# New m inside the assignment's last chunk, and a readout whose first chunk goes cluster group by cluster group

### What is the reference?

```python
def _L1_conv_ref(x, m):                       # m: 1024 x 512
    xf = jnp.transpose(x, (0, 2, 3, 1)).reshape(-1, c)      # 8192 tokens
    score = _l2norm(xf) @ _l2norm(m).T
    idx = jnp.argmax(score, axis=1)
    counts = jax.ops.segment_sum(jnp.ones(xf.shape[0], dtype=xf.dtype), idx, num_segments=k)
    esum = jax.ops.segment_sum(xf, idx, num_segments=k)
    emean = esum / (counts[:, None] + EPS_MEAN)
    new_m = m * MOVING_AVG_RATE + emean * (1.0 - MOVING_AVG_RATE)
    soft = jax.nn.softmax(score, axis=1)
    out = soft @ new_m
...
x = x + _L1_conv_ref(_gn(x), L1_conv_m)
```

### What was edited?

- Within `assign`'s last chunk: m is scaled by RATE before the last adds; the counts are multiplied with ones after the sums of group 2; after the add of group 3 VectorE makes the shares and the new m of groups 0 to 3, and from then on each add is followed by the new m of its group.
- The first softmax chunk is loaded back into its buffer while `assign` still runs. That buffer is now kept from `assign` into `readout`, which no longer has one of its own.
- In `readout` the splits of the new m and of the first softmax chunk are made in turn, one of 512 columns each, and the first chunk's matmuls go group by group (k outside, m inside) as these come. Chunk 1 is taken out of the loops; the first loads of GpSimd no longer wait on one another.

```diff
--- before.py
+++ after.py
@@ -1416,7 +1416,11 @@
         sc_ps = w.ps("sc_ps", [P, 2, KM])
         tr_ps = w.ps("tr_ps", [P, 2, T])
         sum_ps = w.ps("sum_ps", [P, 2, T])
-
+        share = w.sb("share", [P, KK])
+        ones = w.sb("ones", [P, 1])
+
+        s_step = w.sem("new_m_step")
+        s_cnt = w.sem("counts_done")
         s_x = keep.x_loaded
         s_v = w.sem("v_done")
         s_vh = w.sem("v_hi_done")
@@ -1486,9 +1490,10 @@
             for u in range(2):
                 sp.sem_inc(st_e[u], 16)
             chunks(sp, main)
+            sp.wait_ge(st_e[0], 16 * NG // 2 + 16)
+            sp.dma_start(et[:, 0], d.soft[0]).then_inc(keep.e_loaded, 16)
             store(NG - 1, 1)
-            for u in range(2):
-                sp.wait_ge(st_e[u], 16 * NG // 2 + 16)
+            sp.wait_ge(st_e[1], 16 * NG // 2 + 16)
 
         @block.gpsimd
         def _(pool):
@@ -1632,6 +1637,15 @@
                     elif not first:
                         turn_exp(g - 1, TT - 1, g)
 
+            def count_all():
+                pe.wait_ge(s_step, 1)
+                pe.wait_ge(s_ct, TT * NG + TT + 1)
+                pe.wait_ge(s_et, 2 * TT * NG + 2 * TT)
+                for k in range(KK):
+                    last = nc.tensor.matmul(tr_ps[:, 0, k:k + 1], keep.count[:, k * P:(k + 1) * P], ones[:],
+                                            start=True, stop=True)
+                last.then_inc(s_cnt, 1)
+
             pe.sem_inc(s_vt, TT)
             pe.sem_inc(s_tt, 2 * TT)
             pe.sem_inc(s_sc, 1)
@@ -1641,6 +1655,8 @@
                 sums(NG - 1, 1, k)
                 if k == 0:
                     turn_exp(NG - 1, TT - 1)
+                if k == 2:
+                    count_all()
 
         @block.vector
         def _(dve):
@@ -1710,11 +1726,33 @@
                             add(g - 1, k)
                 softmax(g, TT - 1)
 
+            def shares():
+                dve.wait_ge(s_cnt, 1)
+                nc.vector.tensor_scalar(share[:], tr_ps[:, 0, 0:KK], MEAN_EPS, None, ALU.add).then_inc(s_step, 1)
+                dve.wait_ge(s_step, 3)
+                nc.vector.reciprocal(share[:], share[:]).then_inc(s_step, 1)
+                dve.wait_ge(s_step, 4)
+                nc.vector.tensor_scalar(share[:], share[:], 1.0 - RATE, None, ALU.mult).then_inc(s_step, 1)
+                dve.wait_ge(s_step, 5)
+
+            def new_m(k):
+                dve.wait_ge(s_ad, KK * (NG - 1) + k + 1 + 2)
+                nc.vector.scalar_tensor_tensor(keep.m[:, k, :], keep.sums[:, k, :], share[:, k:k + 1], keep.m[:, k, :],
+                                               ALU.mult, ALU.add).then_inc(s_step, 1)
+
             split(0)
             chunks(dve, main)
+            nc.vector.memset(ones[:], 1.0).then_inc(s_step, 1)
+            nc.vector.tensor_scalar(keep.m[:], keep.m[:], RATE, None, ALU.mult).then_inc(s_step, 1)
             for k in range(KK):
                 add(NG - 1, k)
-            dve.wait_ge(s_ad, KK * NG + 2)
+                if k == 3:
+                    shares()
+                    for before in range(3):
+                        new_m(before)
+                if k >= 3:
+                    new_m(k)
+            dve.wait_ge(s_step, KK + 5)
 
 
 def readout(nc, keep, d):
@@ -1722,19 +1760,13 @@
     with ExitStack() as ctx:
         w = Place(nc, ctx, "ro")
         nm = [w.sb("nm_hi", [P, KK, DIM], F32R), w.sb("nm_lo", [P, KK, DIM], F32R)]
-        share = w.sb("share", [P, KK])
-        ones = w.sb("ones", [P, 1])
-        et = w.sb("et", [P, 2, KK, T])
+        et = keep.et
         ep = [w.sb("e_hi", [P, 2, KK, T], F32R), w.sb("e_lo", [P, 2, KK, T], F32R)]
         x1 = w.sb("x1", [P, 2, KC, T])
         o_ps = w.ps("o_ps", [P, 2, KC, T])
 
-        s_step = w.sem("step")
-        s_one = w.sem("ones_set")
-        s_cnt = w.sem("counts_done")
-        s_nm = w.sem("new_m_done")
-        s_nh = w.sem("new_m_hi")
-        s_nl = w.sem("new_m_lo")
+        s_nh = w.sem("new_m_and_first_e_hi")
+        s_nl = w.sem("new_m_and_first_e_lo")
         s_e = [w.sem(f"softmax_loaded{i}") for i in range(2)]
         s_x = [w.sem(f"x1_loaded{i}") for i in range(2)]
         s_eh = w.sem("e_hi_done")
@@ -1747,7 +1779,8 @@
 
         def chunks(eng, body):
 
-            with eng.Fori(0, NG // 2) as i:
+            body(1, 1, 0)
+            with eng.Fori(1, NG // 2) as i:
                 for u in range(2):
                     body(2 * i + u, u, i)
 
@@ -1759,7 +1792,13 @@
                 pool.wait_ge(s_st[u], 16 * i + 16)
                 pool.dma_start(x1[:, u], d.x1[g]).then_inc(s_x[u], 16)
 
-            chunks(pool, body)
+            pool.dma_start(x1[:, 0], d.x1[0]).then_inc(s_x[0], 16)
+            pool.dma_start(et[:, 1], d.soft[1]).then_inc(s_e[1], 16)
+            pool.dma_start(x1[:, 1], d.x1[1]).then_inc(s_x[1], 16)
+            pool.wait_ge(s_nl, 2 * KK)
+            with pool.Fori(1, NG // 2) as i:
+                for u in range(2):
+                    body(2 * i + u, u, i)
 
         @block.sync
         def _(sp):
@@ -1776,12 +1815,14 @@
 
         @block.scalar
         def _(act):
+            act.sem_inc(s_eh, 1)
+            act.wait_ge(keep.e_loaded, 16)
             for k in range(KK):
-                act.wait_ge(s_nm, k + 1)
                 nc.scalar.activation(nm[0][:, k, :], keep.m[:, k, :], ACT.Copy).then_inc(s_nh, 1)
+                nc.scalar.activation(ep[0][:, 0, k, :], et[:, 0, k, :], ACT.Copy).then_inc(s_nh, 1)
 
             def body(g, u, i):
-                act.wait_ge(s_e[u], 16 * i + 16)
+                act.wait_ge(s_e[u], 16 * i + 16 * u)
                 act.wait_ge(s_o, KC * g + KC)
                 nc.scalar.activation(ep[0][:, u], et[:, u], ACT.Copy).then_inc(s_eh, 1)
 
@@ -1790,12 +1831,6 @@
         @block.tensor
         def _(pe):
             pe.sem_inc(s_o, 2 * KC)
-            pe.wait_ge(s_one, 1)
-            for k in range(KK):
-                last = nc.tensor.matmul(o_ps[:, 0, 0, k:k + 1], keep.count[:, k * P:(k + 1) * P], ones[:],
-                                        start=True, stop=True)
-            last.then_inc(s_cnt, 1)
-            pe.wait_ge(s_nl, KK)
 
             def body(g, u, i):
                 pe.wait_ge(s_eh, g + 1)
@@ -1807,27 +1842,25 @@
                                             [t[:, u, k, :] for t in ep], k == 0, k == KK - 1)
                     last.then_inc(s_o, 1)
 
+            for k in range(KK):
+                pe.wait_ge(s_nl, 2 * k + 2)
+                for m in range(KC):
+                    last = split_matmul(nc, o_ps[:, 0, m, :], [t[:, k, m * P:(m + 1) * P] for t in nm],
+                                        [t[:, 0, k, :] for t in ep], k == 0, k == KK - 1)
+                    if k == KK - 1:
+                        last.then_inc(s_o, 1)
             chunks(pe, body)
 
         @block.vector
         def _(dve):
             dve.sem_inc(s_r, 2 * KC)
-            dve.sem_inc(s_el, 2)
-            nc.vector.memset(ones[:], 1.0).then_inc(s_one, 1)
-            nc.vector.tensor_scalar(keep.m[:], keep.m[:], RATE, None, ALU.mult).then_inc(s_step, 1)
-            dve.wait_ge(s_cnt, 1)
-            nc.vector.tensor_scalar(share[:], o_ps[:, 0, 0, 0:KK], MEAN_EPS, None, ALU.add).then_inc(s_step, 1)
-            dve.wait_ge(s_step, 2)
-            nc.vector.reciprocal(share[:], share[:]).then_inc(s_step, 1)
-            dve.wait_ge(s_step, 3)
-            nc.vector.tensor_scalar(share[:], share[:], 1.0 - RATE, None, ALU.mult).then_inc(s_step, 1)
-            dve.wait_ge(s_step, 4)
+            dve.sem_inc(s_el, 3)
             for k in range(KK):
-                nc.vector.scalar_tensor_tensor(keep.m[:, k, :], keep.sums[:, k, :], share[:, k:k + 1], keep.m[:, k, :],
-                                               ALU.mult, ALU.add).then_inc(s_nm, 1)
-            for k in range(KK):
-                dve.wait_ge(s_nh, k + 1)
+                dve.wait_ge(s_nh, 2 * k + 1)
                 nc.vector.tensor_tensor(nm[1][:, k, :], keep.m[:, k, :], nm[0][:, k, :].bitcast(F32),
+                                        ALU.subtract).then_inc(s_nl, 1)
+                dve.wait_ge(s_nh, 2 * k + 2)
+                nc.vector.tensor_tensor(ep[1][:, 0, k, :], et[:, 0, k, :], ep[0][:, 0, k, :].bitcast(F32),
                                         ALU.subtract).then_inc(s_nl, 1)
 
             def split(g, u):
@@ -1840,7 +1873,6 @@
                     dve.wait_ge(s_o, KC * g + m + 1 + 2 * KC)
                     nc.vector.tensor_tensor(x1[:, u, m, :], x1[:, u, m, :], o_ps[:, u, m, :], ALU.add).then_inc(s_r, 1)
 
-            split(0, 0)
             with dve.Fori(0, NG // 2 - 1) as i:
                 for u in range(2):
                     split(2 * i + u + 1, 1 - u)
@@ -1894,11 +1926,12 @@
                 keep.m = w.sb("m", [P, KK, DIM])
                 keep.sums = w.sb("sums", [P, KK, DIM])
                 keep.count = w.sb("count", [P, KM])
```

(3 more changed lines are left out.)

### What does the profiler show before the change?

The page is one execution under the profiler, slowest core; times in us unless marked ns, Lnnn a source line. Parts: engine busy times, 40 slices in busy tenths (PEclk is TensorE's granted clock), DMA queues, the critical chain, the costliest instruction groups (busy, mean ns, idle before and its releaser), DMA issues. The chain is left out here.

```text
span 4901.3 us, 120019 instructions
## 1 busy us (share of the span) xinstructions
PE 4639.4 (95%) x47164; PEld 2944.2 (60%) x47164; DVE 4118.8 (84%) x4354; ACT 2973.6 (61%) x6011; POOL 3376.0 (69%) x1680
## 2 busy tenths in 40 slices
PE   6999899995899999999999999999998899999999
PEld 5666666663455555555555555555554688887787
DVE  7888888877999999999999999999997667676332
ACT  2666666665777777767777777777764445453111
POOL 0667677775999999999999999999997222222000
PEclk9999999997999999999999999999999999999999
DMA  4444443334323332333233323332332111111453
GB/s 167 146 152 159 164 151 135 140 143 153 94 77 97 97 97 79 96 97 97 79 97 97 98 80 97 96 98 80 98 96 79 50 67 78 78 77 80 187 204 137
DMA packets 195578, 538.37 MB, mean 110 GB/s; under 512 B 15904, under 2 KB 15920, under 8 KB 186016
## 3 DMA queue, kind: packets, MB, share of 16 engines
q1 hardware_dynamic: 190000, 480.31, 29.7%
q0 software_dynamic: 5104, 51.35, 2.6%
HBM read 329.22 MB, written 202.38 MB: 108 GB/s over the span
## 5 line engine op out<-in xcount | busy, mean ns | idle before, releaser
L1047 POOL TENSOR_TENSOR sc_hc<-sc_hc,sc_c_rep 128x1024 f32<-128x1024 f32 x1024 | 2396.6, 2367 | 184.3 <-ACT sc_state L1060 182.0
L1248 DVE TENSOR_TENSOR_SCAN sc_hc<-l_m,sc_state,sc_ring 128x512 f32<-128x512 f32 x2048 | 2429.8, 1257 | 25.4 <-PE sc_ring L1171 17.6
L1092 ACT ACTIVATE l_m<-l1s_v,l_neg_a 128x512 f32<-128x512 f32 x2048 | 1351.9, 707 | 1.0 <-DMA l1s_v<-spill 1.0
L1171 PEld LDWEIGHTS sc_ring<-sc_diag,l1s_iota 64*64 64x64 f32 x32768 | 889.0, 133 | 699.5 <-issue 699.3
L1171 PE MATMUL sc_ring<-sc_diag,l1s_iota 64*64 64x128 f32 x32768 | 1102.3, 275 | 8.1 <-DVE sc_hc L1248 5.8
L1181 PE MATMUL sc_y_ps<-sc_hc,sc_fold 128*64 128x512 f32 x4096 | 997.4, 608 | 29.3 <-POOL sc_hc L1047 24.8
L1060 ACT ACTIVATE sc_state<-sc_hc 128x2 f32<-128x2 f32 x1024 | 206.0, 201 | 639.6 <-DVE sc_hc L1248 639.6
L923 PE MATMUL sc_o_ps<-l1s_et,l_sums 128*128 128x512 f32 x1024 | 557.5, 631 | 11.8 <-ACT l_count L913 11.8
L1503 POOL TENSOR_TENSOR l_count<-l_count,as_oh 128x1024 f32<-128x1024 f32 x64 | 182.4, 2850 | 507.0 <-DVE as_oh L1686 507.0
L1181 PEld LDWEIGHTS sc_y_ps<-sc_hc,sc_fold 128*64 128x64 f32 x4096 | 249.9, 136 | 414.6 <-issue 378.4
L71 PE MATMUL fr_mm<-fr_xn_hi,l0f_w_in_hi 128*128 128x512 f32 x1024 | 436.9, 427 | 27.0 <-DVE fr_delta L708 11.8
(11 more groups left out here) (186 smaller groups left out, 6539.4 us busy)
## 6 DMA issues: line engine op xcount, KB each, us to landing
sc_duz<-spill SPq DMA_DIRECT2D x128, 768.0 KB, 5.9
l1s_v<-spill SPq DMA_DIRECT2D x256, 256.0 KB, 4.0
spill<-fr_z SPq DMA_DIRECT2D x64, 512.0 KB, 2.8
spill<-fr_u SPq DMA_DIRECT2D x32, 1024.0 KB, 9.9
spill<-fr_du SPq DMA_DIRECT2D x32, 1024.0 KB, 4.3
spill<-fr_delta SPq DMA_DIRECT2D x32, 1024.0 KB, 6.4
sc_c_rep<-bc SPq DMA_DIRECT2D x128, 256.0 KB, 4.3
soft<-l1s_et SPq DMA_DIRECT2D x16, 2048.0 KB, 6.2
```

The lines of the kernel that those rows point to most:

```text
L1047: nc.gpsimd.tensor_tensor(hc[:, p], hc[:, p], c_rep[:, 2 * q:2 * q + 2, :], ALU.mult).then_inc(s_hp, 1)
L1092: nc.scalar.activation(da[:, p % 4, r, :], delta[:, i % 2, p % 2, :], ACT.Exp, scale=keep.neg_a[:, c:c + 1]).then_inc(s_da, 1)
L1171: done = nc.tensor.matmul(to[:, :, k::4], dut[rows, i % 2, k, HALF * h:HALF * h + HALF], diag[rows, u, 4 * q + c:4 * q + 4:2, k, :], start ...
L1248: nc.vector.tensor_tensor_scan(hc[:, p, r, :], da[:, p % 4, r, :], ring[:, SLOT[at], r::2], state[:, i, 2 * p + r:2 * p + r + 1], ALU.mult ...
```

### How long did it take before?

| what | value |
|---|---|
| time, median of 3 runs | 4900.57 us (4899.47 to 4906.98) |
| profiled execution: its own time / span of the trace | 4903.02 us / 4901.3 us |
| TensorE matmul busy | 4639.4 us (95%) |
| VectorE, ScalarE, GpSimd busy | 4118.8, 2973.6, 3376.0 us |
| mean granted TensorE clock | 0.982 |
| chain that ended last, by engine | PE 7%; the other 93% is not followed |

### What happened to the run time?

Change in run time: -0.33%.

The changed kernel took 4889.11 us, median of 13 runs (4877.88 to 4897.21), beside 4901.48 us for the kernel before, median of 13 (4895.25 to 4907.62). The ratio is 0.9967 with a 95% interval of 0.9958 to 0.9977: 0.33% faster, which on the 4900.57 us known ahead is 16.2 us (11.3 to 20.6), or 4884.4 us (4880.0 to 4889.3).

The account below looks back on a forecast made before the run. The prediction took TensorE, nearly idle between assignment and readout, as what everything waits for: 19.7 us less 8.7 to 7.3 of new work gains 11.0 to 12.4 us, giving 4889.2 us, range 4886.6 to 4892.4.

Parts of the forecast that it names:

- the chain between the last sum and it: Between assignment's last cluster sum and the first readout matmul: 19.7 us of waiting, to be cut by 11.0 to 12.4 us.
- New work on the chain: From assignment's end to the first readout matmul: work put in place of the 19.7 us, 7.3 to 8.7 us.
- Counts between two sums: Assignment's last chunk, TensorE: the counts add at most 2.8 us, less if quicker in a stream already going.
- The fifth add held back by 3.3 us: Assignment's last chunk: VectorE's shares and four new m at k == 3 delay this add; about 1.1 us stays.
- Last add and last new m 1.4, into the block 0.9, first slices 2.1: Assignment's end to the first readout matmul group: three stretches of the new chain, in us, slices overlapped on ScalarE and VectorE.
- a readout chunk costs it the same 96 matmul passes before and after: Readout, TensorE: the matmul work per chunk is unchanged, so the change gains nothing there.
- The 0.43 spacing at the start stays as it was: Start of the readout: the slow matmul spacing, 0.43 us against 0.23, is the same after the change.
- the strongest way to the other side: Readout's first chunk wholly at the lower clock: 19 us, some 2 paid already, ending at about 4907 us.

### Why was the prediction right in its main mechanism and wrong in its size?

The forecast was 4889.2 us, 4886.6 to 4892.4, by a gain of 11.4 us. The ratio gives 16.2 us (11.3 to 20.6), 4884.4 us, below that range. The interval of the ratio, 4880.0 to 4889.3 us, just reaches the forecast, and the median of 13 runs, 4889.11, lies on it; that is luck, as the traces show 14.77 us gained behind the last common point, where the range ended at 14.0. 3.45 us of them come from a step that the forecast had wrong. Without it the traced gain would be 11.3 us, close to the forecast's 11.4, but as 12.41 less 1.1 that the lower clock took and the forecast had left out.

**The main cause of the gain, right.** The forecast said that the first readout matmul would come 11.0 to 12.4 us sooner, since the chain between the last sum and it is cut. It came 12.41 us sooner (35.67 us after the start of the last softmax scaling of the assignment before, 23.26 after), at the upper edge. That is the main cause of the gain: 12.41 of the 14.77 us that the two traces show behind that point. New work on the chain was put at 7.3 to 8.7 us and measured 7.28 (3.21 by which the last add came later, and 4.07 behind it):

- Counts between two sums, "at most 2.8 us": 1.84 us busy, where they had taken 2.78 at the start of the old readout. The forecast guessed that a stream already going would make them quicker; it was the clock, 1.00 granted here and 0.66 there (2.78 x 0.66 = 1.83).
- The fifth add held back by 3.3 us, 1.1 us left of it on TensorE: it came 2.0 us late (3.90 us after the fourth, in place of 1.87), as 3.3 is the length of VectorE's work ahead of it and part of that fell where VectorE had been idle; TensorE waited once, 1.03 us. So the result of this step was right and its working only in part.
- Last add and last new m 1.4, into the block 0.9, first slices 2.1, together 4.4 us: 4.07 us from last add to first matmul.

**Which part carries it.** The parts don't add up; each frees what another hides. With the new m moved and the early load, but the old whole-chunk order kept, the first matmul came 2.0 us sooner than in the kernel before: ScalarE's and VectorE's splits, until then hidden behind new m, stood on the chain. With the group-by-group order and the early load alone it came 8.5 us sooner. All together give 12.41, more than the 10.5 of the two, though both of these had the early load. And with everything but the early load it came only 3.2 us sooner, as the 2 MB take 9.29 us.

**The step that failed: "a readout chunk costs it the same 96 matmul passes before and after".** By this the forecast put the gain of the readout's TensorE work at nothing, with no reason beside the count of passes. The count is the same, their spacing is not. A chunk took 21.97 us before and 21.76 after, 228.9 and 226.7 ns a matmul, some 3.4 us over the readout. The cause is neither the new order nor the loops: the old kernel with its two small tiles put behind the large ones, and nothing else, had the period 21.76 and was 3.49 us shorter from first matmul to end (358.85 to 355.36); the changed kernel with 64 unused bytes ahead of e_hi had 21.97 and was 3.40 us longer (356.49 to 359.89). With x1, the tile of the residual, alone moved by 64 bytes it stayed 21.76. So the address of the split softmax, the operand that streams through TensorE in each of these matmuls (the moving operand), does it. That tiles moved could be seen in the diff: `share`, `ones` and `et` leave the readout. The forecast did not look at addresses at all.

**"The 0.43 spacing at the start stays as it was": wrong by 1.1 us.** At the granted clock of 0.51, the lower level (1.2 GHz), the readout began for 3.4 us before and for 5.9 us after. Before, the clock fell during the 18.1 us in which TensorE only made the counts, and was partway through its low stretch when the readout began; after, it fell about 1 us before the readout began (0.89 on the mean of the 4.7 us ahead). What was gained by starting sooner was thus not taken at full rate. First matmul to end is 356.49 us here and 355.36 where the old kernel had only its tiles moved, 1.13 us. The same shows in the changed kernel itself: with only its early load taken away, the readout began with 3.4 us at the lower level, and first matmul to end was 355.34. Together 3.45 - 1.1 = 2.35, beside the 2.36 measured. The Trainium skill, "TensorE: Matmul & The Clock Gate", section "Wait — 56ns, not 53.3ns?", gives 426.7 ns for a 512-column matmul at the lower level; the trace agrees with 0.43 us. What the forecast named as the strongest way to the other side, the lower clock through the whole first chunk, did not happen: 5.9 us of it, then 1.00.

**The range was too narrow.** It held only doubt about the stretch that changes. The runs of the changed kernel alone cover 19.3 us (4877.88 to 4897.21), and its trace and that of the kernel before differ by 10.3 us ahead of the change: the front, with unchanged program, took 1102.3 to 1119.5 us in the eight traces, and the scan 2654.5 to 2664.3. This scatter goes with the clock. The front had a mean granted clock of 0.96 where it took 1102.3 us and 0.95 where it took 1113.4. The scan took 2654 to 2655 us in four traces, with 30 us at the lower level, and 2663 to 2664 us in the other four, with 52 to 56 us. Why the clock falls more often in one execution than in the next was not tried.

What stays open: 14.8 us are traced, the ratio says 16.2 with an interval down to 11.3. The rest is within the scatter, and no cause for it is claimed. Why 64 bytes matter to the matmul, and whether other offsets do more, was not tried.

### What carries over to other kernels?

Where one engine waits at the seam of two stages, list what each other engine does there, not only the one on the chain: taking VectorE's 5.4 us of new m away, with the softmax loaded early too, was worth 2 us, since 7.3 us of ScalarE stood right behind it, and it took slices, early work and an early load together to get 12.4. Before saying that an unchanged loop costs the same, compare the addresses of its operands: a small tile ahead of the matmuls' moving operand cost 1% of every matmul. And where the effect is some 0.3%, cut both traces at the last common point; whole spans here differ by more than the effect.

### What did the runs show of the hardware?

- A 64-byte shift of the moving operand in SBUF (e_hi at byte 122176 or 122112) changed the spacing of 128x128 by 512 fp32r matmuls from 228.9 to 226.7 ns, seen in both directions: the two traces at 122176 have the first, the six at 122112 the second. The same shift of x1, which VectorE and the DMA queues use, did nothing. The Trainium skill, "TensorE: Matmul & The Clock Gate", section "Wait — 56ns, not 53.3ns?", has 215.7 ns for a warm back-to-back matmul of 512 columns; these, each with its own weight load, were 11 to 13 ns above it.
- A shorter pause does not have to mean a shorter stretch at the lower clock: after 18.1 us with little work TensorE began with 3.4 us of it, after 4.1 us of idleness with 5.9.
- The counts (16 passes of one column) took 2.78 us at a mean granted clock of 0.66 and 1.84 us at 1.00, so passes of one column followed the clock as well.
